# A fused adaLN attention and mixture-of-experts kernel: values' low halves ahead of the next rotation, LN1 over ten chunks, the third head scaled ahead of two rotary sums, x loaded in three parts

## The diff under test

In DVE's projection phase `values_lo` is called before `rot_products` of the chunk instead of behind it and behind the LayerNorm work. The eight steps of the next batch's first LayerNorm, which stood at chunks 7 to 11, two at most of these chunks, stand at chunks 6, 7, 8, 9, 10, 12, 13 and 15, one at each. GpSimd does both `x_add` and `normalise` of head 2 after the sum of chunk 17, and the sums of chunks 18 and 19 behind them; ACT takes the high halves of these two chunks at heads 1 and 2 instead of 0 and 1. x comes in three loads: batch 0 as before, batch 1 (512 KB) where all the rest (3584 KB) was loaded, and batches 2 to 7 (3072 KB) behind the last swap of batch 0.

```diff
--- before.py
+++ after.py
@@ -201,7 +201,7 @@
 
         c_loaded = sem("c_loaded")
 
-        x0_loaded, x_loaded = sem("x0_loaded"), sem("x_loaded")
+        x0_loaded, x1_loaded, x_loaded = sem("x0_loaded"), sem("x1_loaded"), sem("x_loaded")
         wqkv_loaded, wo_loaded = sem("wqkv_loaded"), sem("wo_loaded")
         small_loaded = sem("small_loaded")
         consts_set = sem("consts_set")
@@ -310,6 +310,7 @@
 
         V_AT = {6: 0, 8: 1, 10: 2, 12: 3}
         S_AT = {11: 0, 14: 1, 17: 2}
+        LN1_FIRST, LN1_REST = {6: 0, 7: 1, 9: 2, 12: 3}, {8: 0, 10: 1, 13: 2, 15: 3}
         ROT_AT = {1: 16, 2: 17, 3: 18, 7: 19}
         UNITS = []
         for n in range(6, NQK):
@@ -405,7 +406,7 @@
             mod_rows(ra, 0, 0, 2, rows_a_loaded)
             mod_rows(rb, 0, 2, 3, rows_b_loaded)
             sp.wait_ge(weights_lo_set, NPIECE)
-            sp.dma_start(xs[:, TT:, :], xd[:, TT:, :]).then_inc(x_loaded, 16)
+            sp.dma_start(xs[:, TT:2 * TT, :], xd[:, TT:2 * TT, :]).then_inc(x1_loaded, 16)
 
             def swap_halves(b, n):
 
@@ -423,6 +424,8 @@
             for b in range(B):
                 for n in range(NKV, NQK):
                     swap_halves(b, n)
+                if b == 0:
+                    sp.dma_start(xs[:, 2 * TT:, :], xd[:, 2 * TT:, :]).then_inc(x_loaded, 16)
                 if b > 0:
                     sp.wait_ge(ln2_done, b * TT)
                     mod_rows(rb, b, 2, 3, rows_b_loaded)
@@ -590,9 +593,11 @@
                         normalise(b, 0)
                     if n == 15:
                         normalise(b, 1)
-                    if b > 0 and n in (17, 18):
-                        x_add(b - 1, n - 17)
-                normalise(b, 2)
+                    if n == 17:
+                        if b > 0:
+                            x_add(b - 1, 0)
+                            x_add(b - 1, 1)
+                        normalise(b, 2)
 
             def attention(b):
 
@@ -748,8 +753,8 @@
                     if b > 0 and h in (1, 2):
                         normalise(b - 1, 2 * h - 2)
                         normalise(b - 1, 2 * h - 1)
-                    if h < 2:
-                        rot_hi(b, NQK - 2 + h)
+                    if h in (1, 2):
+                        rot_hi(b, NQK - 3 + h)
                     if b > 0 and h == LN2_AT + 3:
                         router_exps(b - 1)
 
@@ -963,20 +968,22 @@
                 for n in range(NKV - 1 if b > 0 else 0, NQK):
                     if n >= RSLOTS:
                         rot_lo(b, n - RSLOTS)
+                    if n - 1 in V_AT:
+                        values_lo(b, V_AT[n - 1])
                     if n == 18 and b > 0:
                         residual(b - 1)
                     rot_products(b, n)
                     if b + 1 < B:
                         if n == 4:
                             if b == 0:
+                                dve.wait_ge(x1_loaded, 16)
+                            if b == 1:
                                 dve.wait_ge(x_loaded, 16)
                             statistics(ln1_s(b + 1), (b + 1) * TT)
-                        if 8 <= n < 8 + TT:
-                            modulate_first_rest(b + 1, n - 8)
-                        if 7 <= n < 7 + TT:
-                            modulate_first(b + 1, n - 7)
-                    if n - 1 in V_AT:
-                        values_lo(b, V_AT[n - 1])
+                        if n in LN1_FIRST:
+                            modulate_first(b + 1, LN1_FIRST[n])
+                        if n in LN1_REST:
+                            modulate_first_rest(b + 1, LN1_REST[n])
                     if n in S_AT:
                         maxima(b, S_AT[n])
                     if n - 1 in S_AT:
```

## The computation

```python
mod = (_silu(L0_c) @ L0_wmod).reshape(L0_c.shape[0], 6, 1, -1)
sa, ca, ga, sb, cb, gb = (mod[:, 0], mod[:, 1], mod[:, 2], mod[:, 3], mod[:, 4], mod[:, 5])
h = _layernorm(x, axis=-1) * (1 + ca) + sa
x = x + ga * _L0_attn_ref(h, Wq, Wk, Wv, Wo)   # rope on q and k, causal softmax, @ Wo.T
h = _layernorm(x, axis=-1) * (1 + cb) + sb
x = x + gb * _L0_ffn_ref(h, ...)               # 15 routed experts, top 2, and a shared one
```

## Where the time went without the edit

| | |
|---|---|
| median of 3 runs | 1499.46 us (1497.42 to 1500.32) |
| profiled execution | 1504.14 us, span 1502.5 us, mean granted clock 0.949 |
| PE / DVE / ACT / POOL busy | 1316.5 / 1272.4 / 791.1 / 863.3 us |
| DMA `xs<-x`, 3584 KB | issued at 39.3 us, 13.3 us to landing |
| DMA `rt<-rot` (swap), 128 KB | x320, median 2.3 us to landing |
| DMA of 512 KB (`yk`, `expert_in`, `out`) | median 6.8, 5.6 and 5.3 us to landing |

### Its profile

The page is one execution under the profiler, slowest core; times in us unless marked ns, Lnnn a source line. Parts: engine busy times, 40 slices in busy tenths (PEclk is TensorE's granted clock), DMA queues, the critical chain, the costliest instruction groups (busy, mean ns, idle before and its releaser), DMA issues. The chain is left out here.

```text
span 1502.5 us, 29471 instructions
## 1 busy us (share of the span) xinstructions
PE 1316.5 (88%) x9791; PEld 904.4 (60%) x9791; DVE 1272.4 (85%) x2908; ACT 791.1 (53%) x2207; POOL 863.3 (57%) x1072
## 2 busy tenths in 40 slices
PE   3579999999999999999999999999999339999960
PEld 0146666666666666566656665666667328888850
DVE  5698888898889988988988898888886668999968
ACT  3147637843783477358536843883587124444420
POOL 0365457656856684677478656856775050255555
PEclk7799999999999999999999999999999769999985
DMA  6530031123003310421131123104223262344437
GB/s 235 170 82 1 17 85 42 33 64 92 20 29 92 78 33 8 106 57 33 36 99 36 33 68 88 39 1 110 61 69 133 69 186 75 91 128 129 126 107 267
DMA packets 78639, 121.31 MB, mean 81 GB/s; under 512 B 11695, under 2 KB 49714, under 8 KB 77372
## 3 DMA queue, kind: packets, MB, share of 16 engines
q1 hardware_dynamic: 66588, 96.18, 23.9%
q0 software_dynamic: 7680, 19.06, 3.7%
q10 hardware_dynamic: 4224, 4.19, 0.8%
HBM read 49.96 MB, written 29.57 MB: 53 GB/s over the span
## 5 line engine op out<-in xcount | busy, mean ns | idle before, releaser
L559 POOL TENSOR_TENSOR pr<-pr,rinv 128x512 f32<-128x512 f32 (+3 forms) x512 | 365.4, 744 | 178.1 <-DVE rinv L937 178.1
L549 POOL TENSOR_TENSOR rot<-rot,rt 128x512 f32<-128x512 f32 x160 | 209.6, 1313 | 228.4 <-DMA rt<-rot 227.6
L696 ACT ACTIVATE pr<-ps,negm 128x512 f32<-128x512 f32 (+3 forms) x512 | 269.9, 545 | 57.9 <-DVE negm L932 57.8
L703 ACT ACTIVATE pt_hi<-ps 128x512 f16<-128x512 f32 (+1 forms) x384 | 174.8, 527 | 117.7 <-PE ps L1370 115.9
L914 DVE TENSOR_TENSOR rot<-ps,ropes 128x1024 f32<-128x1024 f32 x160 | 194.8, 1223 | 46.9 <-PE ps L1268 39.7
L682 ACT CAST qk_hi<-rot 128x512 f16<-128x512 f32 x160 | 99.2, 620 | 237.4 <-POOL rot L549 237.3
L943 DVE SCALAR_TENSOR_TENSOR pt_lo<-ps,pt_hi 128x512 f16<-128x512 f32 (+1 forms) x384 | 215.5, 594 | 10.2 <-ACT pt_hi L703 7.3
L932 DVE TENSOR_REDUCE negm<-ps 128x1 f32<-128x512 f32 (+3 forms) x512 | 222.6, 480 | 0.0
L1370 PE MATMUL ps<-ident,pr 128*128 128x128 f32 x1280 | 165.7, 277 | 20.3 <-POOL pr L559 14.3
L1266 PE MATMUL ps<-qk_hi 128*128 128x512 f16 (+3 forms) x512 | 155.0, 303 | 6.3 <-ACT pr L696 5.2
L1370 PEld LDWEIGHTS ps<-ident,pr 128*128 128x128 f32 x1280 | 141.8, 143 | 29.7 <-POOL pr L559 16.0
(11 more groups left out here) (197 smaller groups left out, 3053.0 us busy)
## 6 DMA issues: line engine op xcount, KB each, us to landing
rt<-rot SPq DMA_DIRECT2D x320, 128.0 KB, 2.3
xt<-expert_in SPq DMA_DIRECT2D x80, 130.0 KB, 2.1
yk<-results SPq DMA_DIRECT2D x16, 512.0 KB, 6.8
stage<-w_t SPq DMA_DIRECT2D x4, 1408.0 KB
expert_in<-hm_b SPq DMA_DIRECT2D x8, 512.0 KB, 5.6
xt<-expert_in SPq DMA_DIRECT2D x32, 128.0 KB, 2.2
out<-yo ACTq DMA_DIRECT2D x8, 512.0 KB, 5.3
xs<-x SPq DMA_DIRECT2D x1, 3584.0 KB, 13.3
```

What stands on the lines that cost most here:

```text
L549: nc.gpsimd.tensor_tensor(rt1[:, r, :], rt1[:, r, :], rt2[:, r, :], ALU.subtract).then_inc(qk_rotated, 1)
L559: last = nc.gpsimd.tensor_tensor(p, p, rinv[:, slot, i:i + 1].to_broadcast([128, w]), ALU.mult)
L696: nc.scalar.activation(pr[:, slot, P_AT[i]:P_AT[i] + w], ps[:, bank, col:col + w], ACT.Exp, bias=negm[:, slot, i:i + 1], accum_out=rsum[:, ...
L703: nc.scalar.activation(pt_hi[:, h % 2, at:at + w], ps[:, bank, 0:w], ACT.Copy, scale=PSCALE).then_inc(probs_t_hi, 1)
```

## A guess before measuring

PE was taken to bound the middle of the kernel, with DVE close behind. Opening 8, value halves 8 and third head 16 make 32 us off 1499.5, less some 1 us for contention: 1468 us, range 1453 to 1485 us.

## Timing with the edit

Faster: a run takes 2.2% less time than it did.

The kernel after takes 1466.84 us (median of 4 runs, 1466.75 to 1468.08), the kernel before in the same session 1499.89 us (1497.42 to 1502.16): 33.1 us less, a ratio of 0.9782 with a 95% interval of 0.9765 to 0.9799. The profiled executions have spans of 1502.5 and 1465.2 us, 37.3 us apart, and mean granted clocks of 0.949 and 0.955. They are single executions; the profiled one of before was itself 4 us slower than the median of its kernel.

A forecast was written before the change was run, and what follows sets the result against it.

The forecast's parts named there:

- Opening: Start of the kernel: with 512 KB of x ahead of the swaps, the first rotation sum comes 7 to 10 us sooner; about 8 us, once.
- Value halves: Projection phases: v_lo ready some 2.5 us sooner, before the rotation, against PE's 15.0 us wait over seven batches; 8 us.
- the cap: Value halves: DVE's work is only moved and it had 1 to 2 us of gaps, so 1.2 us a batch was counted.
- such contention: DVE subtractions running beside GpSimd stretch from 0.7 to 1.8 us; some 1 us taken off the gain.
- Third head: After the projections: head 2 scaled earlier ends PE's 14.3 us wait; 2.3 us in each of seven batches, 16 us.
- What PE gains is kept: Attention after the projections: PE is nearly full there, so its gains are not lost again; no size of its own.
- The way to the other side, 1510 us: Values' high half delays the next rotation, 2 us at two chunks of eight batches, opening gives little; slower by over 0.2%: 0.05.

## Afterwards

### Why the prediction was right, and where its terms were off

The main cause of the gain is that VectorE now computes the low halves of the values ahead of the next rotation instead of behind it, so that TensorE no longer stops for a PSUM bank: in the kernel before it waited 15.0 us for these low halves in the window from 280 to 1150 us, in the kernel after not at all. With the value order and the spread LayerNorm taken back the kernel took 1480.1 us instead of 1466.8; with the value order alone taken back 1478.2 us. Between the kernel with both taken back and the one with only the spreading taken back, 1464.5 us, the value order is the whole difference: 15.6 us, across two sessions. The other two gains are nearly as large: 10.3 us for scaling the third head ahead of the last two sums, 9.2 us for the small first load of x. Together 13.2 + 10.3 + 9.2 = 32.7 us of the measured 33.1 us. That the sum closes so well is in part luck: the kernels ran in three sessions, and measured from the kernel before of its own session each part is 13.5, 7.8 and 6.7 us, 28.0 us together.

The forecast of 1468 us with a range of 1453 to 1485 us held; the time was 1466.8 us. Its sum, 8 + 8 + 16 - 1, met the total better than its terms did: the value halves were taken too small and the third head too large, by about 5 us each, and this cancelled.

**Opening, forecast 8 us.** The step was that the first rotary sum waits because its swaps stand behind a 3584 KB load. Right: with one load again, DVE waited 11.92 us for it where the kernel after waits 3.53 us, and the kernel took 1476.0 us, 9.2 us more. The Trainium skill (DMA: Bandwidth & Descriptors, Queues, rings and completion order) states that each engine consumes the descriptors of a ring in order. The trace agrees: the same swap is of use 9 us earlier with 512 KB ahead of it.

**Value halves, forecast 8 us.** The mechanism was right and the size was not: this term was 13.2 us by the runs, and in the two traces the projection phases of batches 1 to 6 (from the LayerNorm statistics at chunk 4 to the residual) are 17.3 us shorter. The step that failed is the cap. I took 1.2 us a batch because DVE seemed to have only 1 to 2 us of gaps in the phase, read off one batch. The wait was misread as well: the 15.0 us do not lie in seven batches but in five, batches 2 to 6 (counted from 0), at 2.5 to 3.4 us each; batch 1, ahead of the window, has 1.1 us, and the last batch, which has no LayerNorm of a next one, has none. Summed over the projection phases of batches 1 to 6, DVE's idle time was 29.3 us, nearly 5 us a batch, and PE was itself waiting for DVE in them. It fell to 11.5 us while the phases became 17.3 us shorter; the waits of DVE's rotations for PE's products, over batches 1 to 7, fell from 39.7 to 19.4 us. PE's idle time in them went from 11.4 us to nothing. In the fourth batch DVE was idle for only 2.3 us, and yet its phase became 3.6 us shorter (48.58 to 44.94 us), as DVE's busy time fell too, from 45.56 to 43.75 us. So the idle time of one engine, read off one batch, was no bound on the gain.

**LayerNorm spread over more chunks.** The forecast gave it no term of its own, only that no LayerNorm pair stands ahead of the values. In the projection phases of batches 1 to 6 it is worth 2.9 us where the values come last and nothing where they come first, and in batch 0 it costs: with the old placing and the new value order the kernel took 1464.5 us, 2.4 us less than the whole change (4.3 us by the traces). In that batch DVE is busy without a gap between chunks 4 and 19, so an operation that takes longer there makes the whole stretch longer. The timeline of DVE and of POOL shows the stretching in the fourth batch of the kernel after:

```profile
471.92 0.48 DVE L844 SCALAR_TENSOR_TENSOR hm_a<-xn,rstd,rows_a 128x256 f32<-128x256 f32 x1
472.31 1.75 DVE L924 TENSOR_TENSOR qk_lo<-rot,qk_hi 128x512 f16<-128x512 f32 x1
```

```profile
472.24 1.28 POOL L552 TENSOR_TENSOR rot<-rot,rt 128x512 f32<-128x512 f32 x1 [1.29 <-DMA rt<-rot]
```

The subtraction takes 0.68 us when it runs alone. Here it began 0.07 us after GpSimd's sum and ended at 474.06 us, 0.54 us after the sum's end at 473.52 us: the two overlap for 1.21 us, and the subtraction took 1.07 us longer than alone. The Trainium skill (SBUF — State Buffer, SBUF: two separate sides) states that a VectorE instruction with two SBUF inputs and a GpSimd instruction that reads SBUF exclude each other from a shared pair of ports, for the whole of the one that started first. The trace agrees to within these 0.14 us. In batch 0 two subtractions of 0.68 us became 1.75 and 1.76 us by the new placing. The forecast took 1 us for such contention in all; the stretch in batch 0 alone is 2.4 us longer with the spreading than without.

**Third head, forecast 16 us.** Right in kind, too large: with the scaling back behind the last two sums the kernel took 1477.1 us, 10.3 us more, and the wait of PE for the scaled probabilities was 10.5 us again. The forecast counted 2.3 us in each of seven batches, from a wait of 14.3 us and up to 3.4 us of idle PE behind one projection phase. The window with the 14.3 us holds six of the seven batches; with batch 1 the kernel before waits 16.0 us, and 11.7 us with the third head alone put back. The 4.3 us between are there only when the projection phase and the load are as before too, most of them in batches 2 to 4 (2.9, 2.9 and 2.4 us against 1.2, 1.6 and 1.8 us). And part of the idle time was not this wait: in the 25 us after the residual PE still lacks 0.9 to 1.6 us a batch in the kernel after.

**What PE gains is kept.** Right but for 2 us: from head 0 to head 11 the kernel after needs 56.06 to 56.16 us in each of six batches, and with both edits of the projection phase taken back it is 56.04 to 56.15 us, where the kernel before needed 57.17 to 59.27 us. Between the residual and head 0 some is lost: these stretches are 72.00 us over seven batches in the kernel after, and 69.99 us with both edits taken back.

**The way to the other side, 1510 us.** The high halves of the values did not hold up the next rotation. DVE waited for them four times in seven batches, 1.5 us in all.

**What stays open.** The trace of before has 5.2 us more in its projection phases than the kernel in which only the value order and the LayerNorm steps are put back. PE is busy 4.7 us longer in them (276.18 against 271.50 us) and idle only 0.6 us longer. Most of that goes with TensorE's clock. In the profiled execution of before it was granted at 0.93 in the 25 us after two of seven residuals and at 0.97 over two of six projection stretches, and at 1.00 in all of them after the change. In these two projection stretches PE was busy 46.73 and 46.98 us, and 44.92 and 45.40 us in the same batches with both edits put back: 3.4 us. Another 1.6 us are in the fourth batch, whose stretch holds seven products more before (317 against 310). By the shares the clock costs 2 x 0.07 x 25 + 0.03 x (48.87 + 49.43) = 6.4 us in all, an estimate from one execution. The forecast had no term for it.

The falls stand at the very waits that the change removes. In the kernel before the clock fell to 0.50 four times (batches counted from 0): at a 2.14 us and a 2.26 us wait of PE for v_lo (batches 2 and 6), and at a 2.65 us and a 1.74 us wait for the scaled probabilities (batches 2 and 5). Each fall came within the wait or up to 1.3 us behind it and lasted about 3 us. With the third head alone put back the clock fell once, right behind a wait of 1.67 us. In the kernels that scale the third head early it did not fall between 160 and 1130 us, though two of them have waits of up to 3.0 us for v_lo; and a wait of 2.70 us in batch 3 of the kernel before left it at 1.00. The mean granted clock was 0.945 to 0.951 in all runs of the kernel before that give one, and 0.951 to 0.956 in those of all other kernels. So the falls went with the waits, but no run tells why some waits bring one and others do not.

```profile
345.54 0.39 PE L1266 MATMUL ps<-wqkv_hi,hT_hi 128*128 128x512 f16 x1 [2.14 <-DVE v_lo L924]
388.40 2.40 PE L1370 MATMUL ps<-ident,pr 128*128 128x128 f32 x10 [2.65 <-POOL pr L559]
```

```profile
386.00:388.00 2.00, 0.00 (x0) 0.00 (x0) 1.97 (x10) 0.00 (x0) 2.00 (x4) 0.94 0.00 0
388.00:390.00 2.00, 1.60 (x8) 1.60 (x9) 0.55 (x2) 0.44 (x1) 2.00 (x4) 0.50 0.00 0
390.00:392.00 2.00, 2.00 (x10) 1.23 (x9) 1.66 (x4) 1.75 (x6) 1.92 (x4) 0.71 0.00 0
```

```profile
375.48:400.48 25.00, 22.25 (x160) 15.41 (x158) 21.04 (x49) 17.96 (x51) 18.98 (x23) 0.93 0.10 24
795.27:820.27 25.00, 23.21 (x164) 15.64 (x162) 21.65 (x51) 18.67 (x52) 19.59 (x24) 0.93 0.10 23
```

All of these are of the kernel before; in the windows the clock is the third number from the end.

### What to carry to other kernels

When a producer waits for a buffer to be freed, look at where the freeing operation stands in the consumer's program, and put it ahead of work that nobody waits for. Four operations of 0.7 us a batch, moved ahead of the next rotation, were worth some 9 to 15 us here. The same holds for a DMA queue: what is needed in 5 us goes ahead of 3 MB that are needed in 100 us. Do not cap such a gain by the idle time of the consumer as read off one iteration, and take back each part on its own: one part of this change, the spreading of LayerNorm, cost 2.4 us that the others hid. And run the whole change again beside the kernels that take a part back, where the differences are a few microseconds.

### What the runs showed of the hardware that was not expected

A change of order alone moved VectorE's busy time. In batch 0, between the rotations of chunks 4 and 19, the same fifteen subtractions took 12.0 us in one placing of the LayerNorm steps and 13.9 us in the other, because they meet GpSimd's sums of 1.27 us at other moments.

TensorE's granted clock fell to 0.50 at the start of batch 0's attention in all kernels, around an idle time of 4.4 us ahead of a head's transposes, but not for equally long. In the kernel after it was low from about 98 to 104.5 us, in the kernel before from about 108 to 111.3 us, and the lead of the kernel after shrank by 0.9 us there: the transposes and value products of one head took 5.06 us after and 4.20 us before. With the LayerNorm steps alone put back, and with the one load alone put back, it was as short as before; with the values put back, alone or with LayerNorm, and with the third head put back it was long. Windows of 5 us of the kernel after:

```profile
95.00:100.00 5.00, 0.55 (x6) 0.36 (x4) 2.70 (x4) 2.49 (x5) 5.00 (x6) 0.77 0.60 127
100.00:105.00 5.00, 5.00 (x23) 3.38 (x23) 3.71 (x9) 3.05 (x9) 2.90 (x3) 0.55 1.05 350
105.00:110.00 5.00, 5.00 (x41) 3.60 (x40) 3.96 (x9) 3.74 (x11) 2.75 (x4) 1.00 0.97 313
```

and windows of 2 us of the kernel before:

```profile
107.00:109.00 2.00, 0.69 (x4) 0.72 (x5) 1.52 (x3) 1.20 (x3) 1.28 (x2) 0.72 0.55 165
109.00:111.00 2.00, 2.00 (x10) 1.66 (x9) 2.00 (x6) 1.31 (x3) 2.00 (x4) 0.50 0.11 36
111.00:113.00 2.00, 2.00 (x15) 1.16 (x14) 1.27 (x3) 2.00 (x8) 1.21 (x2) 0.93 0.00 0
```

0.50 is the lower of the engine's two levels, 1.2 GHz; the transposes and value products of one head ran at it. What makes it last about 3 or about 7 us was not tried. It makes 0.9 us of the 4.5 us by which the traces differ in batch 0 with and without the spreading.
